# Attention and expert layer on one core: the routing-entry transfers of a batch are tied to other events of TensorE

## The edit

Of the pairs left over from batch b-2, the fourth (t = 3) waits for the first context step instead of the end of the previous batch's output product; the fifth for the second context step instead of the first. The norm's factors still stand behind the fifth pair. Except in the last batch, the seventh waits for the second key logits instead of the fourth context step, and the eighth for the first output tile instead of the map product. The first three pairs of batch b-1 wait for the third and the fourth key logits and for the last output tile, instead of output tiles 1, 3 and 5.

```diff
--- before.py
+++ after.py
@@ -429,7 +429,6 @@
 
 
 
-                EARLY = 3
 
                 AHEAD = 5
 
@@ -466,13 +465,18 @@
 
                     if first:
                         return
-                    scatter_late(3, r_done, TILES * b)
-                    scatter_late(4, kt_used, PAIRS * b + 1)
+
+                    scatter_late(3, kt_used, PAIRS * b + 1)
+                    scatter_late(4, kt_used, PAIRS * b + 2)
                     norm_chain(b - 1)
                     norm_again(b - 1, 1 - u)
                     scatter_late(5, kt_used, PAIRS * b + 2)
-                    scatter_late(6, kt_used, PAIRS * b + 4)
-                    scatter_late(7, m_ready, b + 1)
+                    if last:
+                        scatter_late(6, kt_used, PAIRS * b + 4)
+                        scatter_late(7, m_ready, b + 1)
+                    else:
+                        scatter_late(6, k_ready, PAIRS * (b + 1) + 2)
+                        scatter_late(7, o_ready, TILES * b + 1)
                     if isinstance(b, int) and b == CLOSED + 1:
                         wait_apart(pool, mini_table_loaded, 16)
                         for c in range(MINI * BT):
@@ -484,9 +488,12 @@
                     if last:
                         scatter(b - 1, 1 - u, range(AHEAD))
                     else:
-                        for t in range(EARLY):
-                            wait_apart(pool, o_ready, TILES * b + 2 * t + 1)
-                            scatter(b - 1, 1 - u, [t])
+                        wait_apart(pool, k_ready, PAIRS * (b + 1) + 3)
+                        scatter(b - 1, 1 - u, [0])
+                        wait_apart(pool, k_ready, PAIRS * (b + 2))
+                        scatter(b - 1, 1 - u, [1])
+                        wait_apart(pool, o_ready, TILES * (b + 1))
+                        scatter(b - 1, 1 - u, [2])
 
                 batches(pool, body, peeled=2)
                 norm_chain(NB - 1)
```

## The computation

```python
# x: (16, 1024, 256)
q = softmax(x @ Wq, axis=-1); k = softmax(x @ Wk, axis=-2); v = x @ Wv
ctx = einsum('bnd,bne->bde', k, v) * scale
y = einsum('bnd,bde->bne', q, ctx) / D_OUT
x = layernorm(x + y @ Wo + bo)
# experts: T = 16384 tokens, E = 8, F = 1024, capacity 5120 slots an expert
vals, idx = top_k(x @ wr.T, 2)             # gating = softmax over the two
pos = cumsum(mask, axis=0) - 1             # slot of a token in its expert
xg = x_pad[dispatch]
h = gelu(einsum('ecd,edf->ecf', xg, w1) + b1)
y = einsum('ecf,efd->ecd', h, w2) + b2
out = segment_sum(y * g, dispatch)
x = layernorm(x + out)
```

## Where the time went without the edit

| what | value |
|---|---|
| median of 3 runs | 2181.68 us (2174.07 to 2182.72) |
| profiled execution: time / span | 2179.0 us / 2177.2 us |
| TensorE (PE) busy over the span | 2052.9 us, 94% |
| GpSimd (POOL) busy over the span | 1244.0 us, 57% |
| PE busy in 400 us to 450 us, granted clock | 48.28 us, 1.00 |
| PE busy in 100 us to 500 us (eight stretches of 50 us) | 377.07 us of 400 |
| PE busy in 500 us to 600 us, granted clock | 78.66 us of 100, 0.91 and 0.82 |
| entry transfers (line 451), 90 us to 630 us | x256, 1090 ns each, 0.30 us between two |
| longest idle of VectorE ahead of line 759, until GpSimd's line 415 | 6.3 us, once |

### Its profile

One profiled execution on the slowest core, in us unless ns is written; L12 is line 12 of the kernel. 1 busy time (PEld: TensorE's weight loads), 2 busy tenths in 40 slices (PEclk: granted clock), 3 DMA queues, 4 the chain that ended last, 5 costly groups with the idle time before them and its releaser, 6 DMA issues.

```text
span 2177.2 us, 51592 instructions
## 1 busy us (share of the span) xinstructions
PE 2052.9 (94%) x16208; PEld 1986.7 (91%) x16209; DVE 1470.9 (68%) x4360; ACT 1236.0 (57%) x2769; POOL 1244.0 (57%) x1321
## 2 busy tenths in 40 slices
PE   6999999998777999999999999999999999999996
PEld 5888888887677999999999999999999999999996
DVE  3777777776655767667666766676676776666675
ACT  3566666665544656565555556566556656555663
POOL 1276666666744555555555555555455555555554
PEclk9999999999798999999999999999999999999998
DMA  5233433442122212111211211121131111111221
GB/s 182 79 127 122 141 126 114 137 137 89 40 91 88 82 42 85 49 49 60 71 51 48 92 55 53 54 95 55 48 101 61 61 61 63 65 63 63 68 68 51
DMA packets 102241, 173.30 MB, mean 80 GB/s; under 512 B 26179, under 2 KB 70430, under 8 KB 102064
## 3 DMA queue, kind: packets, MB, share of 16 engines
q0 software_dynamic: 45104, 84.59, 12.2%
q1 hardware_dynamic: 57088, 88.18, 12.0%
HBM read 120.52 MB, written 68.97 MB: 87 GB/s over the span
## 4 chain that ended last, share of the span: by engine, by line
PE 59%; issue 3%; DMA 2%; POOL 2%; DVE 1%; ACT 1%; DVEq 1%; another core or an unknown queue 0%; POOLq 0%; ACTq 0%
PE y_ps L1658 29%; PE h_ps L1642 27%; PE tb_ps L1623 2%; DMA rows<-x_rows,pick_idx 2%; POOL rows L1371 1%; DMA out<-y,put_idx 1%; POOL base L1384 0%; DVE h_lo L1575 0%; POOL rstd_b L1377 0%; ACT h_ps L1463 0%; POOL out L1395 0%; ACT h_hi L1466 0%; DVE y_raw L1509 0%; DVE y L1542 0%
## 5 line engine op out<-in xcount | busy, mean ns | idle before, releaser
L1463 ACT ACTIVATE h_ps<-h_ps,b_sb 128x256 f32<-128x256 f32 x1000 | 403.0, 445 | 599.2 <-PE h_ps L1642 588.4
L1658 PE MATMUL y_ps<-w_hi,h_hi 128*128 128x256 f32 x2000 | 573.9, 287 | 16.7 <-DVE h_lo L1575 16.2
L1642 PE MATMUL h_ps<-bt_hi,w_hi 128*128 128x256 f32 x2000 | 560.0, 280 | 4.4 <-issue 2.8
L1658 PE MATMUL y_ps<-w_lo,h_hi 128*128 128x256 f32 x2000 | 560.8, 280 | 0.3 <-issue 0.2
L1658 PE MATMUL y_ps<-w_hi,h_lo 128*128 128x256 f32 x2000 | 560.2, 280 | 0.0
L1642 PE MATMUL h_ps<-bt_lo,w_hi 128*128 128x256 f32 x2000 | 558.8, 279 | 0.9 <-issue 0.9
L1642 PE MATMUL h_ps<-bt_hi,w_lo 128*128 128x256 f32 x2000 | 558.7, 279 | 0.5 <-issue 0.5
L1575 DVE TENSOR_TENSOR h_lo<-h_ps,h_hi 128x512 fp32r<-128x512 f32 x500 | 336.2, 685 | 98.7 <-ACT h_hi L1466 89.6
L1658 PEld LDWEIGHTS y_ps<-w_hi,h_hi 128*128 128x128 f32 x2000 | 378.6, 189 | 22.5 <-DVE h_lo L1575 21.1
L1642 PEld LDWEIGHTS h_ps<-bt_hi,w_hi 128*128 128x128 f32 x2000 | 376.8, 188 | 5.3 <-issue 3.1
L1642 PEld LDWEIGHTS h_ps<-bt_lo,w_hi 128*128 128x128 f32 x2000 | 376.8, 188 | 1.7 <-issue 1.7
(11 more groups left out here) (276 smaller groups left out, 3651.8 us busy)
## 6 DMA issues: line engine op xcount, KB each, us to landing
xt_raw<-in_x_t SPq DMA_DIRECT2D x32, 512.0 KB
x_raw<-in_x SPq DMA_DIRECT2D x64, 256.0 KB
w_raw<-in_w SPq DMA_DIRECT2D x16, 1024.0 KB
x_rows<-x_sb SPq DMA_DIRECT2D x32, 512.0 KB
out<-alone SPq DMA_DIRECT2D x32, 512.0 KB
slot_table<-entry,where POOLq DMA_INDIRECT x256
out<-y,put_idx POOLq DMA_INDIRECT x253
rows<-x_rows,pick_idx POOLq DMA_INDIRECT x250
```

The costliest lines, as they stand in the source:

```text
L1463: nc.scalar.activation(half, half, ACT.Gelu_apprx_tanh, bias=b1_sb[:, bass.ds(e * FT + 2 * g + i, 1)]).then_inc(gelu_done, 1)
L1642: ins = nc.tensor.matmul(h_ps[:, g, (f % 2) * BLK:(f % 2 + 1) * BLK], w[:, c:c + P], v[:, k, :], start=(i == 0), stop=(i == 3 * DK - 1))
L1658: ins = nc.tensor.matmul(y_ps[:, t, :], v[:, g, h:h + P], w[:, c:c + D], start=(f == 0 and t == 0 and part == 0), stop=(f == FT - 1 and t ...
```

## On the chip

Change in run time: +0.54%.

The changed kernel takes 2189.36 us (median of 17 runs, 2179.06 to 2200.2) against 2176.6 us of the kernel before (17 runs, 2171.29 to 2186.64) on the same chip. The ratio is 1.0054 with a 95% interval of 1.0035 to 1.0073, so it is slower by 0.5%, about 12 us. Timed again beside the experiments, on another chip of this kind, it was 2203.07 against 2194.69 us, ratio 1.0037 (1.0019 to 1.0055).

A forecast was written before the change was run, and what follows sets the result against it. The prediction took TensorE to bound the attention part. To 2181.7 us it added about 4 us over 14 batches for the later norm factors and about 1 us in the last batch: 2186 us, range 2175 to 2196 us.

The forecast's parts named there:

- the sum: Whole kernel: 2181.7 us plus 5, from about 4 us over 14 batches and about 1 us in the last batch.
- TensorE bounds the attention part and its gaps end on short chains: Attention part, 100 to 500 us: TensorE busy 377.07 of 400 us; gaps about 1.9 us a batch, through ScalarE and VectorE.
- nobody waits for the table entries, so moving them is worth nothing: Inside a batch: spreading the entry transfers frees GpSimd in stretches, but nobody waits for the entries; credited with nothing.
- the factors come 3.6 us later and VectorE waits for them: Norm's factors: ready near 417.6 instead of 413.98 us; VectorE's read slips to 417.7, ScalarE's context split 1.1 us later.
- this passes on to TensorE with 0.2 to 0.4 us a batch, 4 us in all,: Query logits' copy: TensorE, with 0.33 us in hand, waits; 0.2 to 0.4 us a batch, about 4 us over 14.
- the last batch adds 1 us: Last batch: one more pair ahead of GpSimd's backlog, VectorE already idling 6.3 us for the last factors; about 1 us.
- The strongest other side: Spreading bunched transfers returns a third of TensorE's gaps, 0.6 us a batch: about 2172 us; faster by over 0.5%: 0.12.

## Looking back

### Why the prediction was right in its direction and too small

The forecast was 2186 us, 4.4 us above the 2181.7 us that it started from, with slower as the likelier side. Measured were 2189.4 us and a ratio of 1.0054, about 12 us. That 2189.4 us lies so near the forecast is in part luck: the starting value was the median of three runs, and seventeen runs of the kernel before gave 2176.6 us, so the change cost more than twice the 5 us that the sum gave it. The main cause is one that the sum leaves out: **late in a long run of indirect transfers from GpSimd, the semaphore updates of TensorE reach their readers only about 1 us after the last transfer (0.8 to 1.3 us in nearly all cases of the changed kernel), and the change joins the pair of transfers that meets the start of a batch to the run before it.** Where this catches the start of a batch (a held start), TensorE waited 2.7 to 2.9 us for the transposed keys, 2.0 to 2.2 us in the kernel before (between 100 and 500 us its waits ahead of the context steps went from 8.6 to 17.3 us in all), and behind four of five of these waits its granted clock was 0.50 for 3.4 us; a batch with both took 36.9 us instead of 32.7. A held start cost 3.9 and 4.1 us in two traces of the changed kernel and 2.7 us in two of the kernel before, and the held batches account for all that the stretch from batch 2 to 14 grew by, 9.5 and 6.4 us. With fills of the same length in place of the transfers no start was held. With that pair alone waiting again for VectorE's residual, as the pair at this place did before, the kernel took 1.0005 (0.9983 to 1.0027) of the time before.

- **That TensorE bounds the attention part and its gaps end on short chains** held: 380.9 us busy of 403.8 from the start of batch 2 to that of batch 14, counted from 0.
- **That nobody waits for the table entries, so moving them is worth nothing** is the step that failed. Nobody does wait for the entries, but late in a run the readers of TensorE's semaphores wait for the run to end, and the step gave that no price. The new events did not spread the transfers where it matters: at five of thirteen batch starts they left eight in a row (504.81 to 516.72 us in one), where the kernel before left a gap of 0.89 us or more ahead of the last two each time.
- **That the factors come 3.6 us later and VectorE waits for them** was right in its size: the forecast put them 5.9 us behind the end of the second context step, they came 5.9 us behind it, and VectorE stood still for 2.7 to 2.8 us in all but one of the batches 2 to 14. ScalarE's split of the context came 6.2 us behind that step, 1.0 us later than before; the forecast was 1.1.
- **That this passes on to TensorE with 0.2 to 0.4 us a batch, 4 us in all,** was right as a wait and wrong as a cost. TensorE waited 3.8 us in nine pieces of about 0.4 us ahead of query products, and in exchange the waits ahead of the output product, 8.6 us before, fell to 0.6; undisturbed batches took 32.6 to 32.9 us in both kernels. The profile names no releaser for these pieces; in one batch the product started 0.05 us behind ScalarE's copy out of the query logits, as the forecast had it. The later factors began to cost with one more pair ahead of them: with the third pair moved into the next batch TensorE waited 11.8 us for the context's split, and the ratio was 1.0027 (1.0008 to 1.0046) although no start was held.
- **That the last batch adds 1 us** isn't shown. The attention part behind the start of batch 14 took 4.5 us more in one pair of traces and 0.3 us less in the other (154.9 us before and 154.6 us after), and loading the small table early again left the ratio at 1.0042 (1.0023 to 1.006).
- **The strongest other side, that bunched transfers disturb VectorE or the loads and that spreading them gives time back,** named the right suspects and the wrong victim. Bunched transfers do disturb, but it is TensorE's updates that are late, and this change makes the run longer where it matters.

What stays open: how much of the 12 us is typical. The stretch of batches 2 to 14 grew by 9.5 us in one pair of traces and by 6.4 us in the other; the number of held starts in the kernel before was three and five in two executions, five both times in the changed one; the clock does not fall behind each of them; and moving the pair that meets the start earlier by itself, with all else as before, gave six held starts in its trace and a ratio of only 1.0017 (0.9997 to 1.0037). Why indirect transfers hold the updates back, and why only late in a run, wasn't looked into.

### What to carry to other kernels

That nobody waits for the data of GpSimd's indirect transfers doesn't make them free: a long run of them (mostly four to eight here, 0.3 us apart) delays the semaphore updates of TensorE. Look for readers that start about 1 us after the last transfer of a run with "remote" as their releaser, and put the run where TensorE has other work at hand, not where it passes from one batch to the next. Moving one wait moves the whole run behind it: the line that makes the fifth pair and the norm's factors wait for the second context step showed no cost in the undisturbed batches of the changed kernel, and put into the kernel before alone it made the time 1.9% longer, with eight of twelve starts held.

### What the runs showed of the hardware that was not expected

- In the changed kernel two engines waiting for two different events of TensorE were let go within 0.06 us of each other (517.93 and 517.99 us), 3.1 us after the shown end of the matmul that one of them waited for, and 1.2 us after the end of the last of eight transfers in a row. In the middle of that run VectorE had been let go 0.04 us after the shown end of the matmul that it waited for. With fills of 0.96 us on GpSimd at the same place the same reader waited 0.62 us.
- Held or not is decided by little: in the changed kernel the event that releases the pair at the start of a batch is itself an update of TensorE. Where it was held, GpSimd paused for 1.69 us and the start went undisturbed; where it wasn't, two more transfers followed and the start was held for 2.9 us. So one execution shows batches of 32.7 and of 36.9 us side by side. Single executions of the kernel before spread over 15 us (2171.3 to 2186.6) and of the changed one over 21 us; that this is the reason isn't shown.
- Fills of 4 KB a partition on GpSimd raised VectorE's busy time from 303 to 326 us over twelve batches for the same instructions; with the transfers it was 303 to 304 us in each kernel.
